# The first stage's norm products on ScalarE with scaled rotary tables, and the turns' keys, sums and copies in a new order

## What was changed

In the first stage the norm products (projected head times inverse root) are made by ScalarE, one `activation` with a scale for each of 12 heads, after VectorE's reciprocal; the copy of v moves behind them. The product with the norm scale is no longer made on all 768 elements: `invert` multiplies the cosine and sine rows with the scale for three groups of four heads, and the rotation takes these tables. `invert(t)` comes ahead of `last_writers`, which moves from tiles 1 to 5 and behind to tiles 2 to 7, and the index steps are spread over tiles 10, 11 and 12. SyncE's stores of tile 8 go out before the round trip of the sources through HBM.

In the turns, the keys' first two parts are turned ahead of `values(d, u, 1)` and the third behind it; for turn d+2 the third part is turned behind `expert(d, 0)`. ScalarE copies the third part earlier and copies the probabilities of step 4 ahead of the exponentials of step 5. VectorE makes the sums and reciprocals of the second attention ahead of `attend(d + 1, 4)` and no longer ahead of `attend(d + 1, 5)`. Ahead of the first turn, `fold` and the key copies change places in the same manner. Left out of the diff are the declarations, and of the index steps all that is only wrapped in functions.

```diff
@@ -432,6 +433,7 @@
             sp.dma_start(scale1, a["qk_scale"].rearrange("p (h d) -> p h d", h=QK)).then_inc(s_consts, 16)
 
             def store_kv(t, u):
+                sp.wait_ge(v_copied.sem, v_copied.at(t, 1))
                 sp.wait_ge(roped.sem, roped.at(t, 2))
 
                 sp.dma_start(kv_new.rearrange("(t p) n -> t p n", p=P)[bass.ds(t, 1)].rearrange("a p n -> p (a n)"), kvn[:, u]).then_inc(kv_stored[u], 16)
@@ -460,12 +462,16 @@
 
             with sp.Fori(1, 4) as i:
                 two_tiles(i)
+            store_kv(8, 0)
+            store_q(6, 0)
 
             sp.wait_ge(s_src, 1)
             sp.dma_start(src_d.rearrange("(g p) o -> p g o", p=GP), src[0:GP]).then_inc(s_src_out, 16)
             sp.wait_ge(s_src_out, 16)
             sp.dma_start(al[0:B, 0, 1, :], src_d.rearrange("(b s) o -> b (s o)", b=B)).then_inc(s_src_in, 16)
-            with sp.Fori(4, 7) as i:
+            store_kv(9, 1)
+            store_q(7, 1)
+            with sp.Fori(5, 7) as i:
                 two_tiles(i)
             for t in (PAIRS - 2, PAIRS - 1):
                 store_kv(t, t % 2)
@@ -571,7 +577,7 @@
             def project(t, half, u):
                 pe.wait_ge(xin_l[u], half * 16 + 16)
 
-                pe.wait_ge(normed.sem, normed.at(t, 2 - 4))
+                pe.wait_ge(normed.sem, normed.at(t, 1 - 2))
                 pe.wait_ge(v_copied.sem, v_copied.at(t, 1 - 2))
                 for k in range(KD):
                     pe.wait_ge(s_wqkv[k], 16)
@@ -767,13 +773,14 @@
                     attend(d + 1, 3)
                 pe.wait_ge(sa_mask.sem, sa_mask.at(d, 2))
                 values(d, u, 0)
+                pe.wait_ge(sa_mask.sem, sa_mask.at(d, 4))
+                if ahead >= 1:
+                    turn_keys(d + 1, 1, (0, 1), (0, 1))
                 values(d, u, 1)
-                pe.wait_ge(sa_mask.sem, sa_mask.at(d, 4))
-                if ahead >= 1:
-                    turn_keys(d + 1, 1, (0, 1), (0, 1))
+                if ahead >= 1:
+                    turn_keys(d + 1, 1, (0, 1), (2,))
                     weigh_values(d + 1, 2)
                     turn_probs(d + 1, 3, 2)
-                    turn_keys(d + 1, 1, (0, 1), (2,))
                     scores(d + 1, 4)
                 turn_self_probs(d, 0)
                 pe.wait_ge(va_cop.sem, va_cop.at(d, 2))
@@ -798,12 +805,14 @@
                 turn_rows_of_x(d, 0)
                 turn_rows_of_x(d, 1)
                 if ahead >= 2:
-                    turn_keys(d + 2, 0, (0, 1), (0, 1, 2))
+                    turn_keys(d + 2, 0, (0, 1), (0, 1))
                 expert(d, 0)
                 if ahead >= 2:
+                    turn_keys(d + 2, 0, (0, 1), (2,))
+                if ahead >= 1:
+                    weigh_values(d + 1, PAIRS_T - 1)
+                if ahead >= 2:
                     scores(d + 2, 0)
-                if ahead >= 1:
-                    weigh_values(d + 1, PAIRS_T - 1)
                 expert(d, 1)
 
             turn_queries(PAIRS - 2, 0)
@@ -814,16 +823,15 @@
             pe.wait_ge(normed.sem, normed.at(PAIRS, 0))
             pe.wait_ge(v_copied.sem, v_copied.at(PAIRS, 0))
             fold(0, (6, 7, 0, 1), (2, 3))
-            fold(1, (2, 3, 0, 1), (0,))
+            fold(1, (2, 3, 0, 1), (0, 1))
             pe.wait_ge(q_copied.sem, q_copied.at(PAIRS, 0))
             pe.wait_ge(s_zero, 3)
             turn_keys(0, 0, (4, 5), (0, 1, 2))
             pe.wait_ge(folded_act, 1)
-            scores(0, 0)
-            fold(1, (2, 3, 0, 1), (1,))
-            turn_keys(0, 1, (5, 4), (0, 1, 2))
             pe.wait_ge(folded_dve, 1)
             fold(1, (2, 3, 0, 1), (2,))
+            scores(0, 0)
+            turn_keys(0, 1, (5, 4), (0, 1, 2))
             pe.wait_ge(keys_cop.sem, keys_cop.at(0, 3 * PT))
             attend(0, 1)
             fold(1, (2, 3, 0, 1), (3,))
@@ -1013,11 +1021,21 @@
                     source = bank[2 * u + h // CH][:, h % CH * CHD:(h % CH + 1) * CHD]
                     ins = nc.scalar.activation(sq[:, h], source, ACT.Square, accum_out=ssum[:, u, h:h + 1])
                 ins.then_inc(summed.sem, 1)
-                act.wait_ge(kv_stored[u], half * 16 + 16)
-                nc.scalar.copy(kvn[:, u, CG * CHD:], bank[2 * u + 1][:, CG * CHD:]).then_inc(v_copied.sem, 1)
                 act.wait_ge(summed.sem, summed.at(t, 1))
                 act.wait_ge(inverted.sem, inverted.at(t, 1 - 2))
                 nc.scalar.activation(root[:, u], ssum[:, u], ACT.Sqrt, bias=eps, scale=1.0 / CHD).then_inc(rooted.sem, 1)
+
+            def norms(t, half, u):
+
+                act.wait_ge(inverted.sem, inverted.at(t, 1))
+                act.wait_ge(cosd.sem, cosd.at(t, 1 - 2))
+                act.wait_ge(turned_v.sem, turned_v.at(t, 2 - 4))
+                for h in range(QK):
+                    source = bank[2 * u + h // CH][:, h % CH * CHD:(h % CH + 1) * CHD]
+                    ins = nc.scalar.activation(qk[:, u, h].rearrange("p a d -> p (a d)"), source, ACT.Identity, scale=inv[:, u, h:h + 1])
+                ins.then_inc(normed.sem, 1)
+                act.wait_ge(kv_stored[u], half * 16 + 16)
+                nc.scalar.copy(kvn[:, u, CG * CHD:], bank[2 * u + 1][:, CG * CHD:]).then_inc(v_copied.sem, 1)
 
             def copy_queries(t, half, u):
 
@@ -1030,9 +1048,12 @@
                 for u in range(2):
                     squares(i * 2 + u, i, u, load)
                     copy_queries(i * 2 + u - 2, i - 1, u)
+                    norms(i * 2 + u, i, u)
 
             squares(0, 0, 0)
+            norms(0, 0, 0)
             squares(1, 0, 1)
+            norms(1, 0, 1)
             act.wait_ge(s_win_in, 48)
             for dst, source in ((bq, "bq"), (bk, "bk")):
                 act.dma_start(dst, a[source]).then_inc(s_weights, 16)
@@ -1130,17 +1151,21 @@
                 act.wait_ge(sa_sub.sem, sa_sub.at(d, 2))
                 nc.scalar.activation(pa[:, 1], pa[:, 1], ACT.Exp).then_inc(sa_exp.sem, 1)
                 if ahead >= 1:
+                    copy_keys(d + 1, 1, (0, 1), (2,))
                     copy_probs(d + 1, 6)
                     copy_outputs(d + 1, 1 - u, 2)
                     copy_probs(d + 1, 7)
-                    copy_keys(d + 1, 1, (0, 1), (2,))
                     exp_scores(d + 1, 8)
                     exp_scores(d + 1, 9)
                 for j in range(PT):
                     act.wait_ge(pa_tr.sem, pa_tr.at(d, j + 1))
                     nc.scalar.copy(pa_t[:, j, 0:4].rearrange("p h n -> p (h n)"), bank[2 * j][:]).then_inc(pa_act.sem, 1)
                 if ahead >= 1:
-                    attend(d + 1, 1 - u, 5)
+                    copy_probs(d + 1, 8)
+                    copy_outputs(d + 1, 1 - u, 3)
+                    copy_probs(d + 1, 9)
+                    exp_scores(d + 1, 10)
+                    exp_scores(d + 1, 11)
                     copy_outputs(d + 1, 1 - u, 4)
                 for j in range(PT):
                     act.wait_ge(oa_tr.sem, oa_tr.at(d, j + 1))
@@ -1157,10 +1182,11 @@
                     nc.scalar.copy(x_t[:, j].rearrange("p k n -> p (k n)"), bank[2 + j][:]).then_inc(x_cop.sem, 1)
                 if ahead >= 2:
                     copy_keys(d + 2, 0, (0, 1), (0, 1, 2))
+                if ahead >= 1:
+                    copy_outputs(d + 1, 1 - u, PAIRS_T - 1)
+                if ahead >= 2:
                     exp_scores(d + 2, 0)
                     exp_scores(d + 2, 1)
-                if ahead >= 1:
-                    copy_outputs(d + 1, 1 - u, PAIRS_T - 1)
 
             copy_folded(0, (6, 7))
             act.wait_ge(s_weights, 16 * (WPARTS + 6))
@@ -1169,9 +1195,9 @@
                 act.wait_ge(q_stored[u], 16 * (PAIRS // 2 + 1))
                 act.wait_ge(kv_stored[u], 16 * (PAIRS // 2 + 1))
             copy_keys(0, 0, (4, 5), (0, 1, 2))
+            copy_keys(0, 1, (5, 4), (0, 1, 2))
             exp_scores(0, 0)
             exp_scores(0, 1)
-            copy_keys(0, 1, (5, 4), (0, 1, 2))
             attend(0, 0, 1)
             copy_folded(1, (2, 3))
             for m in range(2, 6):
@@ -1334,23 +1360,23 @@
                 dve.wait_ge(s_writer, wsteps[0])
                 nc.vector.tensor_tensor(src[0:GP], src[0:GP], part[0:GP], ALU.max).then_inc(s_src, 1)
 
-            def tile(t, half, u):
+            def invert(t, u):
                 dve.wait_ge(rooted.sem, rooted.at(t, 1))
                 nc.vector.reciprocal(inv[:, u], root[:, u]).then_inc(inverted.sem, 1)
-                dve.wait_ge(inverted.sem, inverted.at(t, 1))
-                for lo, hi, half_bank in ((0, CH, 0), (CH, QK, 1)):
-                    nc.vector.tensor_tensor(qk[:, u, lo:hi].rearrange("p h a d -> p h (a d)"),
-                                            bank[2 * u + half_bank][:, 0:(hi - lo) * CHD].rearrange("p (h d) -> p h d", h=hi - lo),
-                                            inv[:, u, lo:hi].unsqueeze(2).to_broadcast([P, hi - lo, CHD]), ALU.mult).then_inc(normed.sem, 1)
```

(115 more changed lines are left out.)

## The computation

```python
# x: (32, 64, 512).  One: windowed attention of 32 sequences, 8 query heads in 4 groups, head 64
q = rms(x @ Wq.T, q_norm_scale); k = rms(x @ Wk.T, k_norm_scale)   # x * rsqrt(mean(x*x) + eps) * (1 + scale)
q, k = rope(q, pos), rope(k, pos)         # [x1*cos - x2*sin, x2*cos + x1*sin], pos = kv_lens + t
k_blocks[blk, :, off] = k;  v_blocks[blk, :, off] = v
c = softmax(q k_all^T / 16, last 256 positions only) v_all @ Wo.T
# Two: causal attention of the same rows, 16 heads of 32
x = x + (softmax(causal(qa ka^T / sqrt(32))) va) @ Wo2.T + bo
# Three: one expert matrix per sequence, then a block for the 8 best rows of 64 of each sequence
h = x @ W[id] + b[id]
out = x + ffn(h)                          # top-k rows: rms, attention, gated MLP; the others pass
```

## Baseline

| | |
|---|---|
| median of 3 runs | 1027.8 us (1027.6 to 1028.3) |
| the profiled execution's own time | 1025.51 us |
| its span in the profile | 1023.7 us |
| mean granted TensorE clock | 0.968 |
| PE busy | 919.4 us, 90% |
| DVE busy | 580.6 us, 57% |
| ACT busy | 348.7 us, 34% |
| POOL busy | 305.3 us, 30% |

### Its profile

The page is one execution under the profiler, slowest core; times in us unless marked ns, Lnnn a source line. Parts: engine busy times, 40 slices in busy tenths (PEclk is TensorE's granted clock), DMA queues, the critical chain, the costliest instruction groups (busy, mean ns, idle before and its releaser), DMA issues.

```text
span 1023.7 us, 16657 instructions
## 1 busy us (share of the span) xinstructions
PE 919.4 (90%) x5242; PEld 568.5 (56%) x5242; DVE 580.6 (57%) x1372; ACT 348.7 (34%) x1232; POOL 305.3 (30%) x325
## 2 busy tenths in 40 slices
PE   6689799889899889899889899898997699999996
PEld 2334344447657647657557566576573344747862
DVE  6698863333746735638537547468363474714950
ACT  2343443343443524433434344434321112722100
POOL 6300025356156445445534543560101100000000
PEclk9899899998999999999999999999999799999999
DMA  6543344023425516326246146145193643003420
GB/s 196 174 174 127 118 135 146 14 83 104 150 77 185 176 65 223 111 92 226 75 137 206 53 142 199 53 160 171 63 330 152 226 139 149 1 22 147 161 83 20
DMA packets 48557, 134.72 MB, mean 132 GB/s; under 512 B 16011, under 2 KB 16107, under 8 KB 41058
## 3 DMA queue, kind: packets, MB, share of 16 engines
q1 hardware_dynamic: 30848, 97.62, 27.2%
q0 software_dynamic: 12576, 23.64, 8.1%
q10 hardware_dynamic: 5042, 12.33, 3.5%
HBM read 128.75 MB, written 21.55 MB: 147 GB/s over the span
## 4 chain that ended last, share of the span: by engine, by line
PE 69%; DVE 8%; issue 6%; ACT 6%; POOL 2%; DMA 1%; DVEq 0%; ACTq 0%; POOLq 0%
PE bank L677 6%; PE bank L901 6%; PE bank L748 6%; PE bank L705 6%; PE bank L966 5%; PE bank L733 5%; PE bank L686 5%; PE bank L579 5%; PE bank L650 4%; PE bank L661 4%; PE bank L639 4%; PE bank L696 3%; PE bank L952 3%; PE bank L988 3%; PE bank L613 2%
## 5 line engine op out<-in xcount | busy, mean ns | idle before, releaser
L579 PE MATMUL bank<-arena 128*128 128x512 f32 x256 | 121.3, 629 | 28.4 <-DVE arena L1342 20.2
L1083 ACT ACTIVATE arena<-arena 128x320 f32<-128x320 f32 x128 | 70.9, 556 | 169.9 <-DVE arena L1420 169.8
L579 PEld LDWEIGHTS bank<-arena 128*128 128x128 f32 x256 | 50.2, 201 | 90.1 <-issue 88.1
L1420 DVE CUSTOM_DVE_ANT_0 arena<-bank,arena 128x320 f32<-128x320 f32 x128 | 57.9, 490 | 62.2 <-PE bank L639 49.3
L1682 POOL DMA_INDIRECT arena<-kv_new,arena x80 | 79.9, 999 | 36.2 <-issue 25.6
L1682 POOL DMA_INDIRECT arena<-in_cache,arena x64 | 66.4, 1038 | 29.5 <-issue 16.0
L1739 POOL TENSOR_TENSOR arena<-arena 128x512 f32<-128x512 f32 x16 | 25.4, 1590 | 153.4 <-DVE arena L1479 153.4
L639 PE MATMUL bank<-arena 64*128 64x320 f32 x256 | 52.4, 485 | 19.6 <-DVE arena L1420 11.0
L1014 ACT ACTIVATE arena<-bank 128x64 f32<-128x64 f32 x192 | 39.6, 256 | 86.7 <-PE bank L579 75.5
L1089 ACT COPY arena<-bank 128x384 f32<-128x384 f32 x128 | 59.7, 479 | 26.3 <-PE bank L661 26.1
L1721 POOL TENSOR_SCALAR arena<-arena 128x320 f32<-128x320 f32 x32 | 45.3, 1416 | 71.1 <-DVE arena L1420 67.9
(11 more groups left out here) (190 smaller groups left out, 1750.3 us busy)
## 6 DMA issues: line engine op xcount, KB each, us to landing
arena<-in_w_exp SPq DMA_DIRECT2D x32, 1024.0 KB, 8.7
xh_rows<-arena SPq DMA_DIRECT2D x16, 512.0 KB, 3.1
arena<-in_f_qkv SPq DMA_DIRECT2D x8, 1024.0 KB, 9.5
arena<-in_w_main ACTq DMA_DIRECT2D x10, 512.0 KB
arena<-in_x_t ACTq DMA_DIRECT2D x16, 256.0 KB, 2.7
kv_new<-arena SPq DMA_DIRECT2D x16, 256.0 KB, 2.2
q_turned<-arena SPq DMA_DIRECT2D x16, 256.0 KB, 2.3
arena<-q_turned SPq DMA_DIRECT2D x16, 256.0 KB, 3.4
```

Of the source, the lines that this page charges most:

```text
L579: mm = pe.matmul(bank[2 * u + part][:], x_in[:, u, k, :], w_qkv[:, k, 512 * part:512 * part + 512], start=(k == 0), stop=(k == KD - 1))
L1083: nc.scalar.activation(cols, cols, ACT.Exp, bias=neg_c[:, s % 4:s % 4 + 1], scale=-1.0, accum_out=sum_c[:, s % 4:s % 4 + 1]).then_inc(expe ...
```

## A guess before measuring

TensorE was taken to set the time, busy 919.4 of 1023.7 us, with only its idle time and slow clock to gain: 14 + 3 (first stage) + 13 + 2 (turns) = 32 us, so 1027.8 - 32 = 996 us, between 985 and 1012 us.

## Timing with the edit

Faster: a run takes 4.7% less time than it did.

The kernel after takes 979.9 us (977.1 to 981.0, 4 runs) beside 1028.1 us before: ratio 0.9525, 95% interval 0.9503 to 0.9547. That is 48 us less, where 32 us were forecast.

The account below looks back on a forecast made before the run.

Parts of the forecast that it names:

- the turns' gain: Turns: the new order gives back 13 us of TensorE's waits and 2 us from the clock.
- 2 us of clock: Turns: 2 us less from TensorE's clock, beside the 13 us of waits.
- 26.6 us of waits: Turns, 260 to 740 us: TensorE waits 11.0 for masked scores, 6.3 and 3.1 for key copies, 6.2 for probabilities; 13 expected back.
- out of the way of the masks of step 5: Turns, VectorE: the new order moves two sums from ahead of these masks; part of the 13 us expected back.
- 14 us of waits: First stage: about 14 of 20.2 us of TensorE's waits for VectorE's norm products come back.
- 3 us of slow matmuls: First stage: an estimated 3 us back from 592 ns matmuls that take up to 1194 ns at low clock.
- over 8 us a tile: First stage: VectorE's estimated need while `last_writers` lasts, a reason for no more than about 14 us back.
- some 7 us: First stage: ScalarE's 12 squares and 12 norm products a tile with its copies, just what TensorE needs for a tile.
- The risk named: ScalarE half a microsecond over 9 us a tile: first stage grows 8 us; moved waits cancel the turns' saving: 1036 us.

## Looking back

### Why the prediction missed: the turns were mis-sized by half

The kernel became 48 us faster (1028.1 to 979.9 us); 996 us with a range of 985 to 1012 us had been forecast. The direction and the engine that sets the time were right, and so was the mechanism in the main: TensorE waits for results of the other engines, and its clock falls behind some of the waits. The step that failed is the size of the turns' gain: 13 us of waits and 2 us of clock, 15 us, were forecast, and 22.3 and 4.7 us, 27.0 us, were measured.

The main cause of the measured outcome is that TensorE stopped waiting for the other engines and ran at the full clock more of the time. In the turns its idle time fell from 37.8 to 15.5 us and its busy time for the same 3790 matmuls by 4.7 us; in the first stage idle time fell by 13.8 us and busy time by 5.8 us, together 19.6 us; the stretch between them gave 1.9 us. With the new order of the turns alone the kernel took 997.6 us (30.8 us less by its ratio), and its turns were within 1 us as short as with both parts. So the turns' gain does not need the first stage's.

Point by point:

- Turns, the failed step. The forecast halved 26.6 us of waits for masked scores, keys and probabilities, with the reason that exponentials and masks stay one after the other. They do, but that left only one wait, ahead of the scores of step 5, 0.83 to 1.27 us a turn and 7.5 us in all. The waits for keys and probabilities went entirely. So 19.1 of the 26.6 us went. The forecast also put at nothing 6.6 us in which TensorE stood idle for no cause that the profile shows ("issue"); 3.9 us of them went too.
- The two sums of the second attention were said to be taken "out of the way of the masks of step 5". True, but they then stand ahead of the masks of step 4, whence the new wait. With the sums alone put back the kernel took 9.5 us more, with the order of the keys alone 4.3 us, with the copies of probabilities alone 1.5 us (not clear of the uncertainty); with keys and sums together 19.9 us, 6 us more than their sum. One late result hides another: when the keys come late, the wait that the sums make shrinks from 1.27 to 0.25 us. The gain of all three, 27 us in the turns, is more than their single values of some 15 to 18 us.
- The clock in the turns. Before, each of seven turns had waits of 1.62 and 0.89 us (1.32 and 0.82 us in the last) with 0.81 us of work between them. In four of the seven the granted clock behind them fell to half, and eight transposes took 1.85 to 1.97 us; in the other three they took 1.09 us. After, they took 1.09 us in all seven. Why the clock fell in some of these turns only is open.
- First stage, 14 us of waits and 3 us of slow matmuls forecast, 13.8 and 5.8 us measured. That the 14 us came out is in part luck. Of 20.2 us of waits, 6 us were expected to stay because ScalarE and VectorE would hardly keep up with TensorE, VectorE at over 8 us a tile. Instead VectorE took 7.42 us a tile while the last-writer steps lasted, and five of the six waits, 12.4 us, went entirely. The sixth, of 7.8 us, had never been for VectorE's work: VectorE had itself stood 7.2 us for data of the window on their way through HBM. ScalarE waits for the same data, and one wait of 5.9 us behind it stayed; with the norm products back on VectorE it was there too, at 6.3 us.
- The clock in the first stage. Before, the 16 matmuls of a tile took 8.55, 8.81 and 9.76 us behind waits of 7.79, 2.52 and 5.40 us (granted clock 0.83, 0.81 and 0.73), against 7.05 us at the full clock; one such is left, 8.66 us behind 5.90 us. That is what the Trainium skill describes ("TensorE: Matmul & The Clock Gate", section "HAM oscillation — how this bites in real kernels": waits for data between groups of matmuls leave the next group at 1.2 GHz). The trace agrees for these three; behind three waits of about 1.5 us the clock stayed full.
- What released the banks earlier was taken for work leaving VectorE and for order at once. With the norm products back on VectorE, but ahead of the last-writer and index steps, the kernel took 986.6 us, and the first stage kept 12.8 of its 19.6 us. So 6.8 us are what the products' move to ScalarE adds to the rest, and 12.8 us are the new order together with the scaled tables. The tables took VectorE's tile from 9.06 to 8.57 us, which makes an estimated 3 us of the 12.8; the move took it to 7.42 us. Neither the order nor the move was run without the other changes.
- ScalarE was feared as the next bottleneck at "some 7 us" a tile. Its 12 norm products take 2.57 us of a tile by the timeline, 214 ns apiece, though the mean of one is 350 ns, as they overlap; with squares (2.56 us), root (0.31 us) and two copies (0.57 and 0.46 us) that is 6.5 us, and from 54 to 120 us TensorE takes a tile in 7.32 us with no wait for ScalarE. By the Trainium skill ("ScalarE: Activation LUTs", "What ACT_TABLE_LOAD costs") an estimate for 64 elements with one pointer operand, less the overlap, is 186 + 93 + 53 - 93 = 239 ns; the measurement, 214 ns, decides.
- The risk named, a ScalarE of over 9 us a tile and a moved wait that costs what the order saves, did not occur.

Open: which instructions make the "issue" time at the start of a loop pass, and why less of it remains. It moves with the order of the turns: 6.6 us before, 2.7 us after, 6.3 us with the keys put back, 4.8 us with the sums put back, 4.1 us with the copies put back and 4.1 us with the new turns alone. The wait of 5.9 us that remains in the first stage was not tested either. ScalarE's timeline suggests that it stands behind the window's round trip through HBM and nine transfers it issues from 34.02 us on, ahead of the squares of tile 2:

```profile
30.42 0.46 ACT L1038 COPY arena<-bank 128x256 f32<-128x256 f32 x1
34.02 0.35 ACTq L1059 DMA_DIRECT2D arena<-in_bq  x1
...
38.55 0.36 ACTq L1018 DMA_DIRECT2D arena<-in_x_t  x1
```

### What to carry to other kernels

Where one engine binds and the others answer it in a fixed order, list its waits of one pass; if each has matmuls that could run meanwhile, they may go whole rather than by halves, as five of six and two of three kinds did here. Add the slow-clock time behind them, here a fifth to two fifths on top. Do not value parts of such a change one at a time, as a late wait hides an early one. Release the shared buffer first and do side work behind it: with the scaled tables that kept 12.8 of 19.6 us here, and moving the norm products to another engine added 6.8 us. And follow a wait one step further back: the longest wait for VectorE was one for a transfer.

### What was not expected of the hardware

Two waits of 1.62 and 0.89 us, with 0.81 us of scores between them, were followed by a fall of the granted clock to half in four turns of seven: eight transposes took 1.85 to 1.97 us where 1.09 us is their time at the full clock. In the other three turns the clock stayed full, though in two of them the waits were the same. Behind the single waits of 0.83 to 1.27 us of the new order it stayed full in all seven turns. Twelve small activations of 64 elements in a row take 2.57 us as norm products with a scale read from memory and 2.56 us as squares that also write a sum, 214 ns apiece either way.
